# Routed FFN in 71 tiles of 128 rows in place of 39 tiles of 256 rows

### Which function is being tuned?

```python
x = x + xattn(layernorm(x), ctx_768, ...)      # 16 heads of 64, 73 + 4 context rows, LoRA on each projection
h_in = layernorm(x)
top_logits, top_idx = top_k(h_in @ gate_w, 2)  # gate_w (256, 8)
combine = sum(one_hot(top_idx, 8) * softmax(top_logits))
h = silu(einsum('bsd,edf->ebsf', h_in, w1))    # w1 (8, 256, 512)
y = einsum('ebsf,efd->ebsd', h, w2)            # w2 (8, 512, 256)
out = x + einsum('ebsd,bse->bsd', y, combine)
```

### What does the change do?

The tile size RT falls from 256 to 128 rows and SUB, the number of 128-row groups in a tile, from 2 to 1; the number of tiles NT grows from 39 to 71. The hidden values of a tile, 4 blocks of RT columns, now fill one PSUM bank of 512 and not two, so HALVES is 1 and each step on the hidden values happens once a tile. Counters, buffers and small tables are laid out again for it. The four slots and the order of the steps stay as they are.

```diff
-RT = 256
+RT = 128
 SUB = RT // P
 NT = (TOPK * TOKENS + EXPERTS * (RT - 1)) // RT
...
 UNROLL = 4
+HALVES = FT * RT // 512
...
-        hs = ot_s[:].rearrange("p a m n -> p (a m n)").rearrange("p (s a f n) -> p s a f n", s=2, a=2, f=FT)
+        hs = ot_s[:].rearrange("p a m n -> p (a m n)")[:, 0:4 * FT * RT].rearrange("p (s a f n) -> p s a f n", s=2, a=2, f=FT)
...
-            n = 2 * (t % 2) + j
+            n = HALVES * (t % 2) + j
...
+        def hidden_f32(t, half):
+
+            return h32[:, (HALVES * t + half) % 2, :]
+
+        def hidden_part(part, t, half):
+
+            per = FT // HALVES
+            return hs[:, t % 2, part, per * half:per * half + per, :].rearrange("p f n -> p (f n)")
...
-                for half in (0, 1):
+                per = FT // HALVES
+                for half in range(HALVES):
                     if not (isinstance(t, int) and t < 2):
-                        pe.wait_ge(silu_done, 2 * t - 3 + half)
-                    for m in (2 * half, 2 * half + 1):
-                        o = (m % 2) * RT
+                        pe.wait_ge(silu_done, HALVES * (t - 2) + half + 1)
+                    for m in range(half * per, (half + 1) * per):
+                        o = (m % per) * RT
...
-                pe.wait_ge(h_split, 2 * t + 2)
+                pe.wait_ge(h_split, HALVES * (t + 1))
...
-                for half in (0, 1):
-                    act.wait_ge(h_mm, 2 * t + half + 1)
-                    if not (isinstance(t, int) and t < 1):
-                        act.wait_ge(h_split, 2 * t - 1 + half)
-                    act.activation(h32[:, half, :], h_ps(j, half), ACT.Silu, scale=1 / WSCALE).then_inc(silu_done, 1)
-                    act.wait_ge(silu_done, 2 * t + half + 1)
+                for half in range(HALVES):
+                    act.wait_ge(h_mm, HALVES * t + half + 1)
+                    if not (isinstance(t, int) and HALVES * t < 2):
+                        act.wait_ge(h_split, HALVES * t + half - 1)
+                    act.activation(hidden_f32(j, half), h_ps(j, half), ACT.Silu, scale=1 / WSCALE
+                                   ).then_inc(silu_done, 1)
+                    act.wait_ge(silu_done, HALVES * t + half + 1)
...
-                dve.tensor_copy(tx[:, j % 2].rearrange("p a k n -> p (a k n)"), tx_ps[j % 2]).then_inc(tx_copied, 1)
+                dve.tensor_copy(tx[:, j % 2].rearrange("p a k n -> p (a k n)"), tx_ps[j % 2][:, 0:2 * KD * RT]).then_inc(tx_copied, 1)
```

More of the change, by code:

```diff
@@ L304, in build @@
         xn_flat = xn[:].rearrange("p t d -> p (t d)")
-        past = xn_flat[:, 0:NT * EXPERTS].rearrange("p (t e) -> p t e", t=NT)
-        ge = xn_flat[:, NT * EXPERTS:NT * EXPERTS + 128].rearrange("p (e n) -> p e n", e=EXPERTS)
+        past, past_n = (pt_s[:].rearrange("p a h n -> p (a h n)").bitcast(F32)[:, o:o + NT * EXPERTS].rearrange(
+            "p (t e) -> p t e", t=NT) for o in (2048, 3072))
+        ge = xn_flat[:, 0:EXPERTS * (TOKENS // RT)].rearrange("p (e n) -> p e n", e=EXPERTS)
         start_of = bo_sb[:, 0:NT]
         row_of = bo_sb[:, NT:2 * NT]
-        past_n = x2t[:].rearrange("p k n -> p (k n)")[:, 0:NT * EXPERTS].rearrange("p (t e) -> p t e", t=NT)
         pad_rows = wstage[:].bitcast(I32)[:, 0:SUB * ROW // 2].rearrange("p (c n) -> p c n", c=SUB)
         earlier = wstage[:, 576:576 + NT + NT % 2]
-        new_expert = wstage[0:1, 640:640 + NT]
-        adds_before = wstage[0:1, 704:704 + NT].bitcast(I32)
+        new_expert = wstage[0:1, 704:704 + NT]
+        adds_before = wstage[0:1, 832:832 + NT].bitcast(I32)
         tx_ps = [ps_s[:, s, :].bitcast(F16) for s in (0, 1)]
@@ L476, in hidden @@
             def hidden(t, j):
-                for half in (0, 1):
-                    act.wait_ge(h_mm, 2 * t + half + 1)
-                    if not (isinstance(t, int) and t < 1):
-                        act.wait_ge(h_split, 2 * t - 1 + half)
-                    act.activation(h32[:, half, :], h_ps(j, half), ACT.Silu, scale=1 / WSCALE).then_inc(silu_done, 1)
-                    act.wait_ge(silu_done, 2 * t + half + 1)
+                for half in range(HALVES):
[5 more added lines that the diff above has]
+                    act.wait_ge(silu_done, HALVES * t + half + 1)
                     if not (isinstance(t, int) and t < 2):
                         act.wait_ge(y_mm, t - 1)
-                    act.activation(hs[:, j % 2, 0, 2 * half:2 * half + 2, :].rearrange("p f n -> p (f n)"),
-                                   h32[:, half, :], ACT.Copy).then_inc(h_hi, 1)
+                    act.activation(hidden_part(0, j, half), hidden_f32(j, half), ACT.Copy).then_inc(h_hi, 1)
             def step(t, j):
@@ L534, in rows_in @@
                 if not (isinstance(t, int) and t < 2):
-                    dve.wait_ge(h_mm, 2 * t - 2)
-                dve.tensor_copy(tx[:, j % 2].rearrange("p a k n -> p (a k n)"), tx_ps[j % 2]).then_inc(tx_copied, 1)
+                    dve.wait_ge(h_mm, HALVES * (t - 1))
+                dve.tensor_copy(tx[:, j % 2].rearrange("p a k n -> p (a k n)"), tx_ps[j % 2][:, 0:2 * KD * RT]).then_inc(tx_copied, 1)
             def meta_in(t, j):
@@ L550, in low @@
             def low(t, j):
[L552 to L556, removed]
+                for half in range(HALVES):
+                    dve.wait_ge(h_hi, HALVES * t + half + 1)
+                    dve.tensor_tensor(hidden_part(1, j, half), hidden_f32(j, half), hidden_part(0, j, half),
                                       ALU.subtract).then_inc(h_split, 1)
@@ L671, in _ @@
             pool.wait_ge(pad_made, 1)
-            pool.iota(row_words[:, :, META // 2:META // 2 + 1], [[0, SUB], [0, 1]], base=TOKENS,
+            pool.iota(row_words[:, :, META // 2:META // 2 + 1], [[0, TPB], [0, 1]], base=TOKENS,
                       channel_multiplier=0).then_inc(pad_made, 1)
@@ L676, in _ @@
             pool.dma_start(rows_dram[EXPERTS * REGION:EXPERTS * REGION + RT, :].rearrange("(c p) n -> p c n", p=P),
-                           row_words[:]).then_inc(scattered, 16)
+                           row_words[:, 0:SUB, :]).then_inc(scattered, 16)
             pool.memset(ident_h[:], 0.0).then_inc(consts2, 1)
```

### What did one profiled run look like?

The page is one execution under the profiler, slowest core; times in us unless marked ns, Lnnn a source line. Parts: engine busy times, 40 slices in busy tenths (PEclk is TensorE's granted clock), DMA queues, the critical chain, the costliest instruction groups (busy, mean ns, idle before and its releaser), DMA issues. The chain is left out here.

```text
span 868.3 us, 22947 instructions
## 1 busy us (share of the span) xinstructions
PE 716.4 (83%) x7980; PEld 594.5 (68%) x7981; DVE 559.4 (64%) x1274; ACT 442.7 (51%) x740; POOL 488.3 (56%) x535
## 2 busy tenths in 40 slices
PE   6667888878878978888789779767199999999994
PEld 2245777766766766777667667656178888888894
DVE  6946687686676686776866776866245555555552
ACT  1636675664664655656646656544134443444441
POOL 2117366656566466566564664666316555666565
PEclk9999999989989899899899998988589999999998
DMA  9801011101101101011011011010434565554550
GB/s 276 251 1 39 26 39 37 47 16 61 37 25 62 37 25 56 31 37 45 18 61 37 25 62 37 25 63 23 143 78 83 87 96 94 85 88 86 88 89 5
DMA packets 41676, 54.69 MB, mean 63 GB/s; under 512 B 6320, under 2 KB 36016, under 8 KB 41648
## 3 DMA queue, kind: packets, MB, share of 16 engines
q1 hardware_dynamic: 26176, 35.90, 14.0%
q0 software_dynamic: 14384, 17.33, 11.6%
q10 hardware_dynamic: 1088, 1.08, 0.4%
HBM read 30.36 MB, written 25.76 MB: 65 GB/s over the span
## 5 line engine op out<-in xcount | busy, mean ns | idle before, releaser
L402 POOL DMA_INDIRECT out_x<-pt_s,token_of x78 | 125.2, 1605 | 31.7 <-issue 31.1
L1378 PE MATMUL ps<-ident,prob 128*77 128x128 f32 x512 | 74.9, 301 | 61.2 <-POOL prob L726 61.2
L481 ACT ACTIVATE q_s<-ps 128x512 f32<-128x512 f32 x78 | 46.6, 597 | 133.2 <-PE ps L1307 132.7
L1378 PEld LDWEIGHTS ps<-ident,prob 128*77 128x77 f32 x512 | 65.9, 167 | 66.4 <-issue 65.0
L1307 PE MATMUL ps<-q_s,ffnw 128*128 128x256 f16 x936 | 110.0, 275 | 0.0
L1307 PE MATMUL ps<-xt_s,wq_s 128*128 128x256 f16 x768 | 107.8, 307 | 2.6 <-DVE xt_s L1046 2.6
L719 POOL TENSOR_TENSOR prob<-prob,mx 128x1168 f32<-128x1168 f32 x64 | 77.6, 1234 | 57.6 <-DVE mx L1117 57.2
L554 DVE TENSOR_TENSOR ot_s<-q_s,ot_s 128x512 f16<-128x512 f32 x78 | 54.0, 693 | 85.9 <-ACT ot_s L485 59.6
L1307 PE MATMUL ps<-ffnw,ot_s 128*128 x936 | 108.7, 273 | 0.2 <-issue 0.2
L1307 PEld LDWEIGHTS ps<-ffnw,ot_s 128*128 128x128 f16 x936 | 90.1, 98 | 13.5 <-issue 2.0
L1307 PEld LDWEIGHTS ps<-xt_s,wq_s 128*128 128x128 f16 x768 | 84.4, 110 | 20.2 <-issue 1.9
(11 more groups left out here) (176 smaller groups left out, 1255.5 us busy)
## 6 DMA issues: line engine op xcount, KB each, us to landing
prob<-rows_dram SPq DMA_DIRECT2D x39, 264.0 KB
wstage<-in_ffn_w SPq DMA_DIRECT2D x16, 512.0 KB
x_sb<-in_x SPq DMA_DIRECT2D x4, 1024.0 KB, 11.8
out_x<-x_sb SPq DMA_DIRECT2D x16, 256.0 KB, 2.2
out_x<-pt_s,token_of POOLq DMA_INDIRECT x78
rows_dram<-wstage ACTq DMA_DIRECT2D x4, 264.0 KB
rows_dram<-wstage SPq DMA_DIRECT2D x4, 264.0 KB
pt_s<-in_wq SPq DMA_DIRECT2D x2, 512.0 KB, 4.4
```

Source lines behind the costliest of these rows:

```text
L402: pool.indirect_dma_start(out_rows, bass.IndirectOffsetOnAxis(ap=token_of[:, j % UNROLL, c:c + 1], axis=0), y_sb[:, j % UNROLL, c, :], Non ...
L481: act.activation(h32[:, half, :], h_ps(j, half), ACT.Silu, scale=1 / WSCALE).then_inc(silu_done, 1)
L1378: last = pe.transpose(probs_bank(k)[0:CTX, c * P:c * P + P], prob[:, t, (h + c) * CTX:(h + c + 1) * CTX], ident[:])
```

### What were the times without the change?

| what | value |
|---|---|
| median of the runs | 869.11 us |
| profiled execution, its own time | 870.08 us |
| its span in the profile | 868.3 us |
| mean granted clock of PE | 0.933 |
| busy over the span: PE, DVE, ACT, POOL | 716.4, 559.4, 442.7, 488.3 us |
| 700 to 750 us: PE, PEld, DVE, ACT, POOL busy | 50.00, 44.66, 28.28, 20.62, 29.78 us |
| 700 to 750 us: granted clock, DMA share, GB/s | 1.00, 0.57, 91 |
| scatter-adds of the FFN on POOL | 78, 125.2 us busy, 1605 ns each |

### Faster or slower?

The kernel now needs 14.8% more time.

The changed kernel takes 998.31 us (median; 997.3 to 999.42) against 869.06 us for the kernel before in the same comparison: 1.148 times as long (95% interval 1.1463 to 1.1498), 129 us more. The forecast was 905 us, 880 to 932.

A forecast was written before the change was run, and what follows sets the result against it. The row-load ring was to bound the tiles at 3.7 us each: 71 x 3.72 = 264 us, 42 us more, with 6 us given back at the ends. 869 + 42 - 6 = 905 us, range 880 to 932.

The forecast's parts named there:

- The step that failed: PE's own work for a 128-row tile: transposes 0.22, products 1.34 and 1.31, together 2.88 us; 71 tiles 204 us.
- The row-load ring: Row load to weights to next load, every two tiles: 7.4 us, 3.7 us a tile, ending last; 42 us more.
- the landing: Row load's landing in the ring: 3.19 us for 256 rows, estimated at 2.5 us for 128.
- from the weights to the issue of the load: Ring term from the end of the weights to the issue of the row load: 0.82 us.
- The 0.15 us from PE to ACT: Ring term for the step from PE to ACT, an estimated 0.15 us.
- from the first transpose to the Silu: Ring terms ahead of the Silu: transposes and hidden, 1.57 us, plus an estimated 0.15 us from PE to ACT.
- the row load did shrink with the tile: The prediction said that the row load does not shrink with the tile, yet estimated its landing at 2.5 us.
- The scatter-adds: Scatter-adds, landing 4.28 us after issue with two in flight, allow about 2.5 us a tile and do not bind.
- Start and end: Shorter ends: half the pad fill ahead of the tiles, one scatter behind the last; some 6 us given back.
- The other side: Rival: load wait does not bind, PE keeps 2.88 us a tile, 845 us; faster by over 0.2% got 0.07.

The follow-up runs named there:

- after: The changed kernel itself, with 128 rows a tile: 998.31 us.
- fixed_weights_128: Changed kernel with PE's weight addresses fixed at build time, no expert number loaded and no address computed on PE's sequencer: 898.77 us.
- loads_only_128: Changed kernel with both loads of the expert number kept but unused, and weight addresses fixed: 924.24 us.
- before: The kernel before the change, with 256 rows a tile: 869.06 us.
- fixed_weights_256: Kernel before, 256 rows a tile, with PE's weight addresses fixed, nothing loaded or computed for them: 869.23 us, ratio 1.000.
- one_load_again: Changed kernel with one load of the expert number a tile in place of two, measured again in more rounds: 958.95 us.
- four_loads_256: Kernel before, 256 rows a tile, with each of the two loads of the expert number doubled: 917.19 us, ratio 1.056.

### Why was the prediction wrong?

**The cause.** The change multiplies the tiles by 71/39 and halves PE's work in a tile, but the register work that the trace shows on PE's sequencer for a tile stays as it was: two loads of the tile's expert number and 24 computed weight addresses. In the records that is 5.0 us for a tile of 128 rows (address work 3.1 us at one address every 124 ns, the two loads with their guards 1.5 us, semaphores 0.3 us) and 5.1 us for a tile of 256 rows, where PE itself needed 5.7 us and hid it. Now PE itself needs 2.9 us (4 transposes and 24 products every 56 ns, 12 every 109 ns, as in the run with fixed addresses) and the sequencer's 5.0 us end last. With the addresses fixed when the program is built, so that PE's sequencer neither loads nor computes, the changed kernel took 898.8 us in place of 998.3; the same edit left the kernel before at 869.2 us. With the loads kept and only the address work gone it took 924.2 us, with one of the two loads gone 959.0 us. Two further loads a tile in the kernel before made it 917.2 us. So about 100 of the 129 us are the sequencer's. The other 30 us, 898.8 against 869.1, stay with its work gone, and there the row load ends last (below).

**The step that failed** is "For PE alone a 128-row tile would cost ... 24 products of 128 columns at the transposes' 56 ns ...: 2.88 us". It priced PE by its columns only. The transposes have fixed addresses, and the changed kernel's records have no address computation among them (807.781 to 807.949); the products have one for every 1.5 of them. In the changed kernel the 24 products with w1 ("hidden") came every 84 ns and took 2.15 us, with 0.4 us of standing still ahead of them and 0.7 us ahead of the 12 with w2 ("down"). The sum had no term for the sequencer, so the tile came out at 3.7 us, not at 5.1 us: 71 x 1.4, some 97 us, against a miss of 93 us, 998.3 against 905. With fixed addresses PE kept the 56 ns, 24 products in 1.34 us; the price was right for PE and left out its sequencer.

**The row-load ring** (a slot is loaded anew once DVE has the weights of the tile in it, and its rows must land before PE's transposes), put ahead as the new limit at 3.72 us a tile, is real but second. In the changed kernel's steady stretch the transposes never waited for rows. With the sequencer's work taken away the ring ended last and turned once in 7.35 us for two tiles, against 7.4 us forecast, and the kernel took 898.8 us against 905. The agreement is in part luck, as its terms were off and made up for each other: the landing took 2.06 us and not 2.5 us, and from the weights to the issue of the load it took 1.10 us and not 0.82 us. The 0.15 us from PE to ACT was an estimate that no row showed; from the first transpose to the Silu the ring took 1.77 us (764.57 to 766.34) against 1.57 + 0.15 us. And the row load did shrink with the tile, from 3.19 us to 2.02 us.

**The scatter-adds** stayed off the path, as said: in the changed kernel POOL waited 195.8 us for DVE's results and 10.3 us for landings.

**Start and end** gave back about 5 us, forecast as 6: from the last product to the end 7.5 us after and 11 us before, and the first hidden product 1.3 us earlier.

**The other side**, 845 us with PE at 2.88 us a tile, did not come; it stood behind two limits, the sequencer and then the row load. The direction was right, the size was not: forecast +36 us, measured +129 us.

**What could have been read before.** In the page before nothing shows the sequencer as a limit: PE's idle time put down to issue was 0.2 us in the FFN; the sequencer was 16 or 17 pairs ahead of PE at the load for hidden in 34 of 35 tiles. But the two loads of the expert number a tile, 302 ns each, and the 902 address computations between the products stood in the trace, and the spacing of the latter, 124 ns against 1.5 products of 109 ns (164 ns), showed that the sequencer ran only a little faster than PE at 256 columns. At 128 columns, 56 ns a product and 84 ns for 1.5, it had to fall behind.

The records of the changed kernel agree: the register work stands between the products, and at the load for down, where every product ahead of it had started in all 67 tiles, PE then idled for 0.7 us. Products of 128 columns came every 84 ns with computed addresses and every 56 ns with fixed ones: the address work is what lies between the two.

### What carries over to other kernels?

The work that PE's sequencer did once a tile (loads into registers, addresses computed from them, semaphore values) did not shrink with the tile here: 5.1 us for 256 rows, 5.0 us for 128. Before making tiles smaller, add such work up from the records between the engine's instructions and put it beside the engine's own time for the new tile. The page does not warn of it: with 256 rows PE, at 5.7 us a tile, hid it and had 0.2 us of idle time put down to issue in the whole FFN; with 128 rows it was 82.5 us. Where a tile must be small, load the expert number once and not twice: that brought 39 us here, in a form that gave down the next tile's expert; one that keeps both numbers in registers was not run, nor was sharing the addresses between tiles of an expert. Then look for the next ring, here the row load behind the weights at 3.7 us a tile, with which the small tiles still lost 30 us.

### What did the runs show of the hardware?

- With weight addresses computed from a register PE's sequencer shows one address computation every 124 ns for 1.5 products, and products of 128 columns with a new 128x128 block come every 84 ns on average (24 in 2.15 us, `after`). With fixed addresses they come every 56 ns (24 in 1.34 us, `fixed_weights_128` and `loads_only_128`). Products of 256 columns come every 109 ns with computed addresses (`before`) and with fixed ones, and the kernel took 869.07 us with the first and 869.23 us with the second (`fixed_weights_256`).
- A load of the expert number into a register of PE's sequencer shows 302 ns (median of 142, `after`), and the next instruction behind its guard starts 0.66 us after it (805.522 to 806.178); one of the two taken away was worth 0.55 us a tile (`one_load_again`).
- In the kernel before PE's sequencer has no record for 0.6 us a tile (710.855 to 711.466, ahead of a load of the expert number), and still two more loads, 1.3 us, cost 1.24 us a tile (`four_loads_256`). With four loads the same stretch is 0.5 us (760.696 to 761.199). At the load behind it 16 or 17 pairs of weight load and product stood ahead and were not started, in both kernels, and with unused loads and fixed addresses at 128 rows 17 pairs at most at the load for down; no run changed this lead.
- The landing of a row load took 3.19 us with 256 rows (`before`, the second of four issued together, 629.08) and 2.02 us with 128 rows (`after`, the same load, 629.00); in the ring with fixed addresses it took 2.06 us.
